# Experts in two parts of 32 row tiles in place of three of 16, 24 and 24

## The edit

The parts become two of 32 row tiles. Routing's scatters of part 0 begin at block 12 and not at block 8, four in each block; what is left of them is spread over the weight transposes. One row tile of the next part is scattered before the experts start (three before), and none more before the first expert tile is added (before, up to six). Each part now adds its first group of zero terms ahead of its expert tiles and waits for it to land; the groups are eight for each part.

```diff
-PARTS = [16, 24, 24]
+PARTS = [32, 32]
...
-SCATTERING = 8
-EARLY, AHEAD = 6, 3
+SCATTERING = 4
+EARLY, AHEAD = 1, 1
...
-TRASH = [FIRST[1] * P, FIRST[2] * P, 0]
+TRASH = [FIRST[1] * P, 0]
...
-ZTERMS = [GROUPS_OF[2][:2], GROUPS_OF[2][2:], GROUPS_OF[0] + GROUPS_OF[1]]
+ZTERMS = [GROUPS_OF[1], GROUPS_OF[0]]
...
-        AT = NB + 1 - LASTS[1]
...
-                blocks((6, counts(0, 2)), (AT + 1, counts(1)), (0, output), (3, logits), (8, weights(0, 1)), (2, normed), (8, weights(1, E)))
+                blocks((6, counts(0, 1)), (0, output), (3, logits), (8, weights(0, 1)), (2, normed), (8, weights(1, E)))
...
-                       (5, chosen(0, 2)), (5, tables(1)), (6, placed(0, 2)), (7, zeros), (AT, chosen(1)),
-                       (AT, tables(0)), (AT + 2, placed(1)))
+                       (5, chosen(0, 1)), (5, tables(0)), (6, placed(0, 1)), (7, zeros))
...
-                blocks((1, deviation), (1, normalise), (5, shares(0, 2)), (AT + 1, shares(1)), (2, normed), (8, weights))
+                blocks((1, deviation), (1, normalise), (5, shares(0, 1)), (2, normed), (8, weights))
...
                     if t >= NB - SCATTERING:
                         pool.wait_ge(pos_done, 2)
                         pool.wait_ge(mult_done, t + 1)
-                        for _ in range(3 if t < NB - SCATTERING + 3 else 2):
+                        for _ in range(4):
                             scatter()
...
-                for n in range(len(todo)):
-                    pool.wait_ge(wt_done, n + n // 4 + 2)
+                left = len(todo)
+                for n in range(left):
+                    pool.wait_ge(wt_done, n * 4 * (E - 1) // left + 2)
                     scatter()
...
-            return (z_from(p) + n, ZTERMS[p][n]) if i % 2 == 0 and n < len(ZTERMS[p]) else None
+            return (z_from(p) + n, ZTERMS[p][n]) if i % 2 == 0 and 0 < n < len(ZTERMS[p]) else None
...
                     meta(1)
+                    zero_terms(dve, k, r, zb, z_from(p), ZTERMS[p][0], z_done, z_st)
                     used = tiles_used(dve, p)
...
+                    add_zero_terms(pool, zb, ov, z_from(p), ZTERMS[p][0], z_done, z_st)
+                    pool.wait_ge(z_st[z_from(p) % 2], 16 * (z_from(p) // 2 + 1))
                     for i in range(common(p)):
                         pair(pool, i, used, body)
```

## What the kernel has to compute

```python
logits = jnp.einsum('btd,ed->bte', x, gate_w) + expert_bias      # 12 experts
topk_logits, topk_idx = jax.lax.top_k(logits, 2)
topk_w = jax.nn.softmax(topk_logits, axis=-1)
onehot = jax.nn.one_hot(topk_idx, E_TOT, dtype=x.dtype)
w = jnp.einsum('btk,btke->bte', topk_w, onehot)
w_ffn, w_zero = w[..., :8], jnp.sum(w[..., 8:], axis=-1)
h = _silu(jnp.einsum('btd,efd->btef', x, w1))                    # 256 -> 512
y = jnp.einsum('btef,edf->bted', h, w2)                          # 512 -> 256
out = jnp.einsum('bte,bted->btd', w_ffn, y) + w_zero[..., None] * x
# around it: x = x + gb * out, with x here the normalised and modulated row
```

## The kernel as it stood

| | before |
|---|---|
| time, median of 3 | 2411.39 us |
| the profiled execution, its own time | 2408.76 us |
| its span in the trace | 2407.0 us |
| TensorE busy | 2284.2 us (95%) |
| VectorE busy | 1878.2 us (78%) |
| ScalarE busy | 1670.6 us (69%) |
| GpSimd busy | 724.6 us (30%) |
| granted clock, mean | 0.977 |
| expert tiles that were added to the output | 120 |

### Profiler output for the unedited kernel

The page is one execution under the profiler, slowest core; times in us unless marked ns, Lnnn a source line. Parts: engine busy times, 40 slices in busy tenths (PEclk is TensorE's granted clock), DMA queues, the critical chain, the costliest instruction groups (busy, mean ns, idle before and its releaser), DMA issues. The chain is left out here.

```text
span 2407.0 us, 84927 instructions
## 1 busy us (share of the span) xinstructions
PE 2284.2 (95%) x34552; PEld 1527.7 (63%) x34553; DVE 1878.2 (78%) x3209; ACT 1670.6 (69%) x3057; POOL 724.6 (30%) x878
## 2 busy tenths in 40 slices
PE   7888799999999999999999999999999799999998
PEld 4554345555565565665565555656468689898997
DVE  5887699989889898898898898898648743555664
ACT  5777258777778878878878877878864455555554
POOL 2323211121121121111111111211225567686554
PEclk9999699999999999999999999999998899999999
DMA  6898424663443442543542543320257665665665
GB/s 211 237 269 228 110 46 78 117 136 92 104 101 89 108 101 87 109 101 85 113 99 81 116 97 88 88 67 22 83 178 226 235 127 114 115 132 107 101 106 86
DMA packets 224670, 287.95 MB, mean 120 GB/s; under 512 B 29478, under 2 KB 177990, under 8 KB 223942
## 3 DMA queue, kind: packets, MB, share of 16 engines
q1 hardware_dynamic: 185324, 235.53, 38.6%
q0 software_dynamic: 31872, 41.30, 9.9%
q10 hardware_dynamic: 7136, 6.32, 0.9%
HBM read 143.37 MB, written 138.81 MB: 117 GB/s over the span
## 5 line engine op out<-in xcount | busy, mean ns | idle before, releaser
L244 DVE TENSOR_REDUCE mxc<-ps 128x2 f32<-128x1024 f32 (+4 forms) x1168 | 1284.3, 1147 | 164.1 <-PE ps L231 90.8
L1316 ACT ACTIVATE probs<-ps 128x512 f32<-128x512 f32 (+1 forms) x2240 | 1157.3, 590 | 309.3 <-PE ps L1268 300.5
L1284 PE MATMUL ps<-probs,vs 128*32 128x512 f32 (+3 forms) x5120 | 602.3, 529 | 0.1
L231 PE MATMUL ps<-ks,qs 96*32 96x512 bf16 (+11 forms) x7040 | 491.8, 345 | 30.9 <-DMA qs<-q_parts 15.7
L1268 PE MATMUL ps<-qs,ks 99*32 99x512 bf16 (+3 forms) x7040 | 508.1, 349 | 6.2 <-ACT probs L1316 3.1
L231 PEld LDWEIGHTS ps<-ks,qs 96*32 96x32 bf16 x7040 | 212.5, 97 | 249.2 <-DVE mxc L244 103.3
L1196 POOL TENSOR_SCALAR_AFFINE_SELECT probs<-probs 128x512 f32<-128x512 f32 x256 | 160.1, 635 | 581.1 <-ACT probs L1316 580.6
L1268 PEld LDWEIGHTS ps<-qs,ks 99*32 99x32 bf16 x7040 | 216.7, 95 | 170.5 <-ACT probs L1316 72.2
L2045 PE MATMUL ps<-x_t,w_at 128*128 128x128 f32 x1968 | 242.0, 277 | 0.0
L1268 PE MATMUL ps<-shared 99*32 99x512 bf16 (+3 forms) x3200 | 234.7, 347 | 0.9 <-issue 0.2
L2176 POOL DMA_INDIRECT out<-ys,idx x120 | 192.2, 1602 | 137.8 <-DMA out<-ys,idx 87.0
(11 more groups left out here) (178 smaller groups left out, 2275.2 us busy)
## 6 DMA issues: line engine op xcount, KB each, us to landing
ks<-k_parts SPq DMA_DIRECT2D x66, 256.0 KB, 4.2
qs<-q_parts SPq DMA_DIRECT2D x66, 256.0 KB, 4.3
xs<-slot_x SPq DMA_DIRECT2D x126, 131.0 KB
v_ones<-vout SPq DMA_DIRECT2D x64, 256.0 KB, 4.3
vs<-v_ones SPq DMA_DIRECT2D x64, 256.0 KB, 3.2
attn_t<-o_sb SPq DMA_DIRECT2D x64, 256.0 KB, 3.3
slot_x<-zero SPq DMA_DIRECT2D x48, 262.0 KB, 2.6
q_parts<-parts SPq DMA_DIRECT2D x96, 128.0 KB
```

The costliest lines, as they stand in the source:

```text
L231: ins = pe.matmul(o[at_q, h, 0:n], qs[0:SROWS, h0 + h, i * P + at_q.start:i * P + at_q.stop], ks[0:SROWS, h0 + h, 512 * c:512 * c + n], st ...
L244: return dve.tensor_reduce(mxc[:, h0:h0 + nh, i, c], unit_view(ps, u, at), AX_X, ALU.max)
L1284: ins = pe.matmul(o_ps[SLOT * g:SLOT * (g + 1), lo:QJ], vs[:, r, j, SLOT * g:SLOT * (g + 1)], probs[:, (NKT * r + m) % NPB, g, 0:QJ - lo], ...
L1316: act.activation(probs[:, (NKT * r + m) % NPB, h0:h0 + nh, 0:QJ - lo], st_view(r, s), ACT.Exp, scale=DH ** -0.5).then_inc(exp_done, 1)
```

## Timing with the edit

The kernel now needs 1.1% more time.

The changed kernel took 2436.57 us (median of 4, 2435.19 to 2439.42) against 2411.09 us (median of 4, 2408.73 to 2411.62): ratio 1.0107, 95% interval 1.0084 to 1.0129. It is slower by 25.5 us, inside the forecast range and 9.6 us above its centre. The profiled execution of the changed kernel took 2436.05 us, with a span of 2434.3 us: 27.3 us more than the span of before.

The account below looks back on a forecast made before the run. TensorE was taken to pace the experts at 3.74 us per row tile, GpSimd's scatters the hand-over from routing; +37 (late start) - 15 (tiles) - 6 (boundaries) = +16 us, forecast 2427 us, range 2413 to 2441.

Parts of the forecast that it names:

- The start: Hand-over from routing to experts: 54 scatters instead of 21 follow routing's last multiply; experts start some 37 us later.
- longer routing blocks: Routing on GpSimd: four scatters make a block about 8.5 us; last multiply put at 1887 us, before at 1884.40.
- The tiles: Experts: rows rounded up to whole tiles 16 times instead of 24, 4 of 120 tiles fewer, 15 us saved.
- The boundaries and the queue inside part 0: Experts: one part boundary fewer and a cleaner one left save perhaps 6 us, net of losses inside part 0.
- several us: Inside part 0: GpSimd needs about 8.1 us per pair of tiles against TensorE's 7.5; loss included in the 6.
- The zero terms put first: Start of each part: the first group of zero terms only delays adds that have four buffers of slack.

## Looking back

### Why the prediction was right, and where it was off

The change made the kernel 25.5 us slower, 2436.57 us against 2411.09. The main cause is the late start of the experts. GpSimd issues every scatter of part 0 itself (a scatter is an indirect DMA that writes 128 rows to their slots), and the experts cannot load a slot tile before the last has landed. With 64 scatters in place of 32 the first slot tile was loaded 186.6 us after routing's first multiply instead of 146.0, 40.6 us later, while ScalarE stood idle for 43.9 us and TensorE did nothing at a granted clock of 0.50. Three measurements carry this. With the two parts alone, and the placement of scatters and zero terms as it was, the kernel took 2436.78 us, as slow as the whole change at 2436.57, with the first slot tile at 191.1 us. With three parts put back and everything else of the change kept, the distance was 149.6 us. With 12 scatters more ahead of the experts it grew to 203.0 us; 15.1 of the 16.4 us more are GpSimd's row of scatters, 1.26 us for each.

The time alone would not have shown this. The kernel with three parts put back was no faster, 2440.94 us: its start was early, but its experts took 500.0 us against 481.3 in the kernel before. Each half of the change alone costs about 1%, and both together cost 1% too.

The Trainium skill, page "Perfetto Trace Analysis", section "DMA Instruction — SWDGE (GPSIMD)", says that the profiled end of such a transfer is when the last DSP (a processor of GpSimd) has finished generating descriptors, the orders for the DMA engines, and not when the data has moved. By that rule a scatter's row in the profile is GpSimd's own time; the trace of the changed kernel agrees, with rows of 0.96 us at steps of 1.26 us, while these scatters landed 2.7 us after their issue in the median.

**The start.** The prediction said that 54 scatters in place of 21 would follow routing's last multiply, that the last would end near 1958 us, and that the experts would start about 37 us later. The last ended at 1957.8 us and the first slot tile came 38.0 us later by the clock. The cause and the path were right; that 37 met 38.0 is in part luck. Counted from the start of routing it is 40.6, since the stage ahead happened to end 2.7 us sooner. The 2.6 us that the prediction gave to longer routing blocks were 2.7 (last multiply 107.4 us after the first, against 104.7). The 54 scatters took 70.3 us from the start of the first to the end of the last, where the prediction had 68. And from the last scatter to the first slot tile it was 5.8 us against 4.0, a difference that the prediction did not count.

**The tiles.** The prediction counted half a padded tile for each expert and part, 4 tiles and 15 us. The trace shows 117 tiles in place of 120, 11.2 us. This step was right in kind and 4 us too large.

**The boundaries and the queue inside part 0.** Here a step failed: "One part boundary fewer and a cleaner one that is left give perhaps 6 us more", net of the losses in part 0. The net came to nothing. Beyond the steady 3.735 us for each tile, the experts lost 33.6 us after and 33.1 before. The boundaries did gain, about 7 us: the one that was left cost 4.5 us where the two of before had cost 6.7 and about 1, and TensorE, which makes one up-projection beyond the tiles of each part, made one fewer, 3.7 us. The losses inside part 0 took it back: GpSimd, with two adds, about 2.65 scatters and half a group of zero terms for every pair of tiles, fell behind in part 0, until VectorE waited for buffers and TensorE lost 7.1 us between 2069 and 2102 us. The first and last tiles took 1.0 us more. That it is GpSimd's load was shown twice: with seven of the groups of zero terms left out, the experts took 7.6 us less, and with 12 scatters moved ahead of the experts, 7.3 us less. The prediction had the mechanism in words: it counted 8.1 us of GpSimd against 7.5 of TensorE for each pair of tiles. It put the loss at "several us" without working it out, and a net of 6 left room for about 1 where 7.1 were lost.

**The zero terms put first.** Each part now adds its first group ahead of its tiles and waits for it. The prediction said that this costs nothing behind four buffers. With two long parts one execution without the wait agrees (experts 469.7 us, against 470.6 with it). With three short parts it does not hold. There, with six row tiles of the next part scattered early as in the kernel before, only this group differed in the code from the first slot tile on; the first add came 21.3 us after the first slot tile instead of 13.3, VectorE waited 100.8 us for adds to land instead of 39.5, and the experts took 14 us more than in the kernel before. This is a comparison of two kernels whose routing differs too, and not a run with the group alone put back. Why three parts suffer from it and two do not stays open.

**The sum.** The forecast was +16 us, 2427 us in a range of 2413 to 2441; the measured time lies in its upper third. The spans of the two profiled executions differ by 27.3, the medians by 25.5. Of the 11.3 us missing in the spans, 1.0 is the start (38.0 against 37), 3.8 the tiles (11.2 against 15) and 6.5 the boundary term (0.5 lost against 6 gained). One error was in part hidden: counted from the start of routing, the experts began 3.6 us later than forecast, and the stage ahead of routing ended 2.7 us sooner. The end of that stage, between 1776.5 and 1793.2 us in the eight kernels, stays unexplained, and single spans can't be compared to better than that.

### What to carry to other kernels

Making batches larger to save padding also makes the first batch larger, and everything that must be complete before the first consumer starts then lies on the path: here 3 tiles (11 us) were saved for 41 us of waiting. Before you enlarge a first part, count the instructions that one engine must issue for it, times their step, and compare that with the other work that hides them. And when an engine's work is moved from one stage to another, check its load in the stage that receives it: GpSimd was just at the limit beside the tiles, and what was taken off it there came back as time, 7.6 us for seven groups of zero terms and 7.3 us for 12 scatters. A placement that is tuned for one cut into parts is also not neutral for another: what came with the two parts made the kernel of three parts about 1% slower.

### What the runs showed of the hardware

- An indirect scatter of 128 rows took GpSimd 0.96 us in most rows and the next began 1.26 us after it, 26 of them in 39 us in which TensorE, VectorE and ScalarE stood idle. An indirect DMA with addition took 1.54 to 1.82 us of GpSimd in the kernel before (1.58 in the median) and landed 3.6 to 6.1 us after its issue (3.9 in the median). The Trainium skill, page "DMA: Bandwidth & Descriptors", section "SWDGE vs HWDGE vs iDMA", says that software on GpSimd computes the descriptors of such transfers. In the changed kernel it was this issue, at a DMA share of 0.26 between 1925 and 1964 us, and not the transfers, that set the time: 12 scatters more lengthened the row by 1.26 us each.
- After 45.9 us without work, at a granted clock of 0.50 (1.2 GHz), the chain has TensorE's first 16 matmuls of the experts at 3.41 us. In the kernel before, where the engine had been idle for 5.5 us, they took 2.69 us at a mean granted clock of 0.67, and in the steady state, at 1.00 (2.4 GHz), they take 1.79 us.
